# An expert layer's loop: weight sums moved to an earlier stage, a reordered TensorE sequence, products on whole quadrants

### What is the reference?

```python
# layer 0's expert network: 8 heads (s), 64 experts each (m), best 4 per token and head
z = einsum('nd,sdr->nsr', xf, P)                    # r = 16
scores = einsum('nsr,smr->nsm', z, C)
topv, topi = top_k(scores, 4)
w = softmax(topv)
h = gelu(einsum('nsr,nskrh->nskh', z, W1[topi]) + b1[topi])   # 32 hidden values per expert
yl = einsum('nskh,nskhr->nskr', h, W2[topi]) + b2[topi]
comb = einsum('nskr,nsk->nsr', yl, w)
out = gelu(comb @ G1 + g1b) @ G2 + g2b

# layer 1's last network: weights rounded to -1, 0, 1 in steps of their mean size
def weight_quant(w):
    scale = 1.0 / maximum(mean(abs(w)), EPS_Q)
    return clip(round(w * scale), -1, 1) / scale
```

### What was edited?

- ScalarE's three `sizes` move from the loop's second half to the end of layer 0's attention. The pack `ffn`, which they read, is loaded before W1 and not after it. The two products that total them and DVE's four small operations on the totals move ahead of layer 0's expert network.
- The dummies in the loop's second half go; others change in number (the 8 and 2 ahead of the loop become 6, 7 become 4 ahead of norm 1, one each is added after norm 0's two transposes, 20 become 24 near the end).
- Half of fill 1 is issued before the first turning. The second half's turnings of weights, and its first fills, are issued earlier; the turning of the shares and the second half's biases go to the end.
- DVE weighs both halves before its first multiplication of hidden values.
- W1's products take 32 rows for 17, W2's 32 columns for 16.

```diff
@@ sync
+                load(sp, "ffn")
+                await_pack(sp, "ffn")
                 load_w1(sp, 0)
...
-                load(sp, "ffn")
-                await_pack(sp, "ffn")
                 load(sp, "attention1")
@@ tensor
                     norm0.tensor(pe, p)
+                    stay_warm(1, 7)
...
                 await_pack(pe, "choice")
-                stay_warm(7, 7)
+                stay_warm(4, 7)
+                pe.wait_ge(sums_cleared, 2)
+                pe.wait_ge(w_measured, 3)
+                nc.tensor.matmul(ps[:, 0, 0:2], all_ones[:, :], w_sums[:, 0:2], start=True, stop=False,
+                                 skip_group_check=True)
+                nc.tensor.matmul(ps[:, 0, 0:1], all_ones[:, :], w_sums[:, 2:3], start=False, stop=True,
+                                 skip_group_check=True).then_inc(w_totalled, 1)
...
-                def fill(f):
-
-                    if f >= 1:
+                def fill(f, heads=range(HH), done=h_done):
+
+                    if f >= 2:
                         pe.wait_ge(gelu_done, ops_through(2 * f - 2))
...
-                    for c, j in places(k):
-                        rows = slice(QUAD * j, QUAD * j + ROWS1)
+                    for c, j in [(c, j) for c, j in places(k) if j in heads]:
+                        rows = slice(QUAD * j, QUAD * (j + 1))
...
-                        last = nc.tensor.matmul(ps[QUAD * j:QUAD * j + R_, 7, h * NT:(h + 1) * NT],
-                                                held["W2"][:, u * R_:(u + 1) * R_], hidden[:, at:at + NT], start=False,
+                        last = nc.tensor.matmul(ps[QUAD * j:QUAD * (j + 1), 7, h * NT:(h + 1) * NT],
+                                                held["W2"][:, u * R_:u * R_ + QUAD], hidden[:, at:at + NT], start=False,
...
+                pe.wait_ge(w_scaled, 2)
                 fill(0)
-                stay_warm(8, 5)
+                fill(1, (0, 1), h_ahead)
+                pe.wait_ge(e_copied, HALVES)
+                stay_warm(6, 7)
                 turn_weights(0)
                 turn_weights(1)
                 await_pack(pe, "experts")
                 await_pack(pe, "w2")
-                stay_warm(2, 5)
-                fill(1)
+                pe.wait_ge(wt_copied[0], 1)
+                turn_weights(2)
+                pe.wait_ge(gelu_done, 1)
+                fill(1, (2, 3))
                 biases(0)
                 fill(2)
+                pe.wait_ge(wt_copied[1], 1)
+                turn_weights(3)
                 second(0)
                 fill(3)
-                turn_weights(2)
                 second(1)
                 fill(4)
-                pe.wait_ge(wt_copied, 3)
-                turn_weights(3)
                 second(2)
                 fill(5)
+                fill(6)
+                second(3)
+                fill(7)
+                second(4)
+                second(5)
+                for f in range(FILLS + 2, 2 * FILLS):
+                    fill(f)
+                    if f < 2 * FILLS - 1:
+                        second(f - 2)
                 biases(1)
                 turn_shares()
-                second(3)
-                for f in range(FILLS, 2 * FILLS):
-                    fill(f)
-                    if FILLS + 2 <= f:
-                        pe.wait_ge(s_copied, 1)
-                        stay_warm(3 if f < 2 * FILLS - 1 else 2, SHARES_BANK)
-                    second(f - 2)
-                second(2 * FILLS - 2)
-                second(2 * FILLS - 1)
-                (the two products with w_sums, moved)
+                for f in range(2 * FILLS - 3, 2 * FILLS):
+                    second(f)
...
-                stay_warm(20, 3)
+                stay_warm(24, 3)
@@ scalar
                 attn0.scalar(act, values0)
+                sizes(0, held["w_in"][:, 0, :], w_q[0][:, 0, :])
+                sizes(2, held["w_in"][:, 1, :], w_q[0][:, 1, :])
+                sizes(1, held["w_out"].rearrange("p a n -> p (a n)"), w_q[1][:, :, :].rearrange("p a n -> p (a n)"))
...
-                    act.wait_ge(h_done, FILLS * h + r // 2 + 1)
+                    if o == 2:
+                        act.wait_ge(h_ahead, 1)
+                    else:
+                        act.wait_ge(h_done, FILLS * h + r // 2 + 1)
...
-                    if o in (7, 9):            (copy of turned weights 2 and 3)
+                    if o in (2, 4):
...
-                    if o == 12:                (copy of the shares: now after the loop)
-                    if o == 14:                (sizes, also at 16 and 18: moved)
@@ vector
                 copy_weights(0)
+                weigh(1)
                 copy_weights(1)
-                dve.wait_ge(wt_copied, 2)
-                for o in range(3):
-                    apply_weights(o)
-                weigh(1)
-                for o in range(3, 6):
+                dve.wait_ge(wt_copied[0], 2)
+                for o in range(OPS):
                     apply_weights(o)
                 dve.wait_ge(best_exp_ready, 1)
                 (sum and reciprocal of best_exp, as before)
-                for o in range(6, OPS):
-                    apply_weights(o)
-                dve.wait_ge(wt_copied, PAIRS)
+                dve.wait_ge(wt_copied[1], 2)
                 for o in range(OPS, 2 * OPS):
                     apply_weights(o)
```

More of the change, by code:

```diff
@@ L446, in program @@
         share_steps, s_turned, s_copied = sem("share_steps"), sem("shares_turned"), sem("shares_copied")
-        w_turned, wt_copied = sem("weights_turned"), sem("weights_copied")
+        w_turned, wt_copied = sem("weights_turned"), [sem(f"weights_copied{h}") for h in range(HALVES)]
+        h_ahead = sem("hidden_product_ahead")
         h_done, gelu_done, mult_done = sem("hidden_product"), sem("hidden_gelu"), sem("hidden_weighted")
@@ L741, in fill @@
                                                 zq[rows, h, 0:NT], start=True, stop=True)
-                    last.then_inc(h_done, 1)
+                    last.then_inc(done, 1)
                 def turn_weights(q):
@@ L771, in biases @@
                 def biases(h):
-                    pe.wait_ge(wt_copied, 2 * h + 2)
+                    pe.wait_ge(wt_copied[h], 2)
                     if h == 0:
@@ L933, in _, with sizes @@
                 attn0.scalar(act, values0)
+                def sizes(column, w, rounded):
+                    await_pack(act, "ffn")
+                    act.wait_ge(sums_cleared, 1)
+                    nc.scalar.activation(rounded, w, ACT.Abs,
+                                         accum_out=w_sums[0:w.shape[0], column:column + 1]).then_inc(w_measured, 1)
+                sizes(0, held["w_in"][:, 0, :], w_q[0][:, 0, :])
+                sizes(2, held["w_in"][:, 1, :], w_q[0][:, 1, :])
+                sizes(1, held["w_out"].rearrange("p a n -> p (a n)"), w_q[1][:, :, :].rearrange("p a n -> p (a n)"))
                 act.wait_ge(o0_classed, 1)
@@ L955, in _ @@
                 preload(ACT.Gelu_apprx_tanh, 1)
[L957 to L962, removed]
                 for o in range(2 * OPS):
                     h, r, bank, (at, width, banks, run) = shape_of(o)
-                    act.wait_ge(h_done, FILLS * h + r // 2 + 1)
+                    if o == 2:
+                        act.wait_ge(h_ahead, 1)
+                    else:
+                        act.wait_ge(h_done, FILLS * h + r // 2 + 1)
                     nc.scalar.activation(hidden[:, at:at + width].rearrange("p (b n) -> p b n", b=banks),
                                          ps[:, bank:bank + banks, 0:run], ACT.Gelu_apprx_tanh).then_inc(gelu_done, 1)
-                    if o in (7, 9):
-                        q = 2 + (o - 7) // 2
+                    if o in (2, 4):
+                        q = 2 + (o - 2) // 2
                         act.wait_ge(w_turned, q + 1)
                         nc.scalar.copy(wt[:, 2 * q:2 * q + 2, :].rearrange("p s t -> p (s t)"),
[L973 to L984, removed]
+                                       ps[:, WBANK[q], 0:2 * NT]).then_inc(wt_copied[q // 2], 1)
+                act.wait_ge(s_turned, 1)
+                nc.scalar.copy(shares[:, :, :].rearrange("p h t -> p (h t)"),
+                               ps[:, SHARES_BANK, 0:HALVES * NT]).then_inc(s_copied, 1)
                 act.wait_ge(g1_done, 1)
@@ L1074, in _ @@
                 dve.wait_ge(sentinels, 1)
+                dve.wait_ge(w_totalled, 1)
+                for k, size in enumerate((E * 2 * FF, E * FF)):
+                    nc.vector.tensor_scalar(w_step[:, k:k + 1], ps[:, 0, k:k + 1], 1.0 / size, Q_EPS, ALU.mult,
+                                            ALU.max).then_inc(w_scaled, 1)
+                dve.wait_ge(w_scaled, 2)
+                nc.vector.reciprocal(w_inv[:, :], w_step[:, :]).then_inc(w_scaled, 1)
+                nc.vector.tensor_scalar(w_unit[:, :], w_step[:, :], 1.0 / 127.0, None, ALU.mult).then_inc(w_scaled, 1)
                 dve.wait_ge(z_done, 2)
```

(5 more changed lines are left out.)

### What does the profiler show before the change?

One profiled execution on the slowest core, in us unless ns is written; L12 is line 12 of the kernel. 1 busy time (PEld: TensorE's weight loads), 2 busy tenths in 40 slices (PEclk: granted clock), 3 DMA queues, 4 the chain that ended last, 5 costly groups with the idle time before them and its releaser, 6 DMA issues.

```text
span 118.0 us, 3369 instructions; the slowest of 8 cores (116.9 to 118.0 us)
## 1 busy us (share of the span) xinstructions
PE 98.4 (83%) x1455; PEld 66.5 (56%) x1469; DVE 68.8 (58%) x176; ACT 56.7 (48%) x106; POOL 34.3 (29%) x52
## 2 busy tenths in 40 slices
PE   6819699987799999889999799977999668999931
PEld 1507299754496465567866556643957246544321
DVE  5002602476403719899974978747227975776981
ACT  5000510635306238978747999264063234758620
POOL 8501388000000006605000000003999995003000
PEclk9999999999999999999999999999999999999997
DMA  3998153637336293760000000000000000000001
GB/s 71 217 253 314 40 186 103 258 108 253 111 94 267 67 387 160 266 254 6 0 6 6 3 0 6 0 0 0 8 0 6 0 0 6 0 0 3 0 0 38
DMA packets 2487, 10.31 MB, mean 87 GB/s; under 512 B 536, under 2 KB 1064, under 8 KB 1832
## 3 DMA queue, kind: packets, MB, share of 16 engines
q1 hardware_dynamic: 2472, 10.09, 25.6%
HBM read 9.98 MB, written 0.11 MB: 86 GB/s over the span
## 4 chain that ended last, share of the span: by engine, by line
PE 53%; DVE 22%; ACT 12%; DMA 6%; issue 4%; SPq 1%; DVEq 0%
PE banks L740 8%; PE banks L570 6%; DMA x_and_tok_w<-in_emb_dram 6%; PE banks L788 6%; PE banks L667 6%; PE banks L698 4%; ACT hidden L967 3%; PE banks L650 3%; PE banks L850 3%; PE banks L225 3%; PE banks L752 3%; DVE a_probs L297 2%; DVE a_row_sum L285 2%; ACT a_probs L276 2%; PE banks L633 2%
## 5 line engine op out<-in xcount | busy, mean ns | idle before, releaser
L570 PE MATMUL banks<-zeros 128*128 128x512 bf16 x112 | 29.7, 390 | 3.2 <-issue 1.6
L1117 DVE TENSOR_TENSOR hidden<-hidden,weights_by_expert 128x864 f32<-128x864 f32 (+1 forms) x22 | 21.4, 1029 | 3.8 <-ACT hidden L967 3.7
L967 ACT ACTIVATE hidden<-banks 128x864 f32<-128x864 f32 (+1 forms) x22 | 18.0, 865 | 4.2 <-PE banks L740 4.0
L570 PEld LDWEIGHTS banks<-zeros 128*128 128x128 bf16 x126 | 11.3, 100 | 12.8 <-issue 1.5
L740 PE MATMUL banks<-z_by_head,w_by_row 17*128 17x144 f32 x256 | 11.2, 300 | 1.4 <-ACT hidden L967 1.4
L1329 POOL TENSOR_SCALAR pack_ffn_f<-pack_ffn_f,w_inverse 128x192 f32<-128x192 f32 (+1 forms) x6 | 4.2, 720 | 26.7 <-DVE ln_xn L113 26.7
L579 ACT ACT_TABLE_LOAD x9 | 11.5, 1283 | 0.9 <-PEq L1525 0.7
L740 PEld LDWEIGHTS banks<-z_by_head,w_by_row 17*128 17x128 f32 x256 | 8.6, 184 | 4.6 <-ACT hidden L967 3.8
L788 PE MATMUL banks<-hidden,pack_w_f 128*16 128x144 f32 x256 | 9.9, 288 | 0.0
L1311 POOL TENSOR_TENSOR expert_exp<-expert_scores,best 128x320 f32<-128x320 f32 x2 | 1.5, 730 | 25.0 <-ACT expert_scores L947 24.8
L788 PEld LDWEIGHTS banks<-hidden,pack_w_f 128*16 128x16 f32 x256 | 6.3, 96 | 2.7 <-issue 1.3
(11 more groups left out here) (177 smaller groups left out, 171.1 us busy)
## 6 DMA issues: line engine op xcount, KB each, us to landing
w_by_row<-in_w_dram SPq DMA_DIRECT2D x2, 1024.0 KB, 6.0
pack_ffn_f<-in_pack_ffn_f_dram SPq DMA_DIRECT2D x1, 1760.0 KB, 7.7
pack_attention_f<-in_pack_attention_f_dram SPq DMA_DIRECT2D x1, 1452.5 KB, 6.3
pack_w_f<-in_pack_w_f_dram SPq DMA_DIRECT2D x1, 1024.0 KB, 6.4
pack_qkv_f<-in_pack_qkv_f_dram SPq DMA_DIRECT2D x1, 594.0 KB, 8.3
pack_sums_f<-in_pack_sums_f_dram SPq DMA_DIRECT2D x1, 592.0 KB, 9.7
pack_choice_f<-in_pack_choice_f_dram SPq DMA_DIRECT2D x1, 512.0 KB, 3.6
x_and_tok_w<-in_emb_dram SPq DMA_DIRECT2D x1, 504.0 KB, 7.3
```

The source lines that it names most:

```text
L570: nc.tensor.matmul(ps[:, bank, :], zeros[:, 0:128], zeros[:, :], start=True, stop=True)
L967: nc.scalar.activation(hidden[:, at:at + width].rearrange("p (b n) -> p b n", b=banks), ps[:, bank:bank + banks, 0:run], ACT.Gelu_apprx_ta ...
L1117: nc.vector.tensor_tensor(own, own, weights, ALU.mult).then_inc(mult_done, 1)
```

### How fast was the old version?

| | us |
|---|---|
| time, median of 3 runs | 119.97 (119.94 to 120.54) |
| the profiled execution's own time | 119.79 |
| its span, slowest core (2) | 118.0 |
| spans of the 8 cores | 116.9 to 118.0 |

### What was predicted before the run?

The prediction took the expert loop to be bound by fills and GELUs in turn, slowed in its second half by sums and dummies. It summed 119.97 - 3.0 + 0.2 to about 117.2 us, range 116.1 to 118.6.

### Did it help?

Faster: a run takes 2.8% less time than it did.

| | before | after |
|---|---|---|
| time, median, us | 120.25 (119.94 to 124.18, 4 runs) | 117.82 (116.80 to 122.41, 4 runs) |
| undisturbed runs, us | 119.94, 119.97, 120.54 | 116.80, 116.89 |
| ratio after to before, 95% interval | | 0.9719 [0.9658, 0.978] |
| first turning of weights to the start of `combined`, each of 8 cores, us | 28.50 | 25.80 to 25.82 |
| `combined` to the end, us | 41.5 (41.8 on one core) | 41.5 |

The change makes the kernel 2.8% faster, 2.2 to 3.4% by the interval. Two of the four later executions had a single core held up (116.9 and 120.6 us beside 114 to 115 us), which is why the median stands above the times of the undisturbed ones.

A forecast was written before the change was run, and what follows sets the result against it.

The forecast's parts named there:

- The loop gains about 3.0 us: Expert loop, 48 us to `combined` at 76.5: `combined` was expected near 73.5 us, a gain of 3.0 us.
- Three turns from 2.6 to 2.0 us, 1.8 us: Loop's second half: taking ScalarE's three sums out returns three turns from 2.6 to 2.0 us, 1.8 us.
- The second half begins 1.7 us sooner: Loop's second half: with turnings, biases and shares moved, its first GELU starts at about 60.9 us, not 62.61.
- Something given back at the end: Loop's end: VectorE's 20 multiplications, 20.1 us, hardly idle; after the last, TensorE still has a second product and a half.
- a ring of fill and GELU: Loop's first half: fill 1.0 us, GELU freeing the next fill's banks 0.9 us; two GELUs per turn of 2.0 us.
- sums and dummies as both inside the ring: Loop's second half: ScalarE's sums (1.05 us and more each) and TensorE's dummies stretch turns to about 2.6 us.
- The sums fit into ScalarE's idle time ahead of the copy of OT: Before ScalarE's copy of OT: sums need about 3.6 us, find 3.77 us idle, and just fit if `ffn` has landed.
- The dummies between norm 0's transposes cost 0.1 to 0.2 us: Between norm 0's transposes: the added dummies cost 0.1 to 0.2 us.
- The whole quadrants should cost nothing: Loop's W1 and W2 products: widening to whole quadrants is free, as a product's time is that of its 144 columns.
- The strongest way to no gain: Loop: wide W2 products take 0.05 us for 0.036 each over 256, adding 3.6 us; time about 120.7 us.

### Why the time fell, and where the prediction was right and wrong

The main cause: the expert loop, from its first turning of weights to the product `combined`, takes 25.80 us for 28.50, 2.70 us less on every core. Nothing else in the trace became shorter by the change (37.0 us from the embedding to the loop and 41.5 us behind the loop, in both). The ratio of the whole times, 0.9719 [0.9658, 0.978], is 2.6 to 4.1 us of 120, which holds these 2.70 us; its middle, 3.4 us, is larger, and where in these few executions the other 0.7 comes from is not shown. About half of the 2.70, 1.43 us, comes from taking ScalarE's sums and TensorE's dummies out of the second half, and 1.27 us from the order: with the order of before put back, and nothing else, the loop took 27.07 us. What lets the gain stand is a third part, W1's products on 32 rows: with W1's products alone back on 17 rows the kernel took 126.17 us.

A "fill" is below a group of 24 products of W1 in the loop, a "turn" the time from one fill to the next in the second half, with two GELUs of ScalarE in it; a "quadrant" is a group of 32 of TensorE's rows.

**The loop gains about 3.0 us: right in kind, 2.70 us measured.** Its three terms were each too large, and their errors partly cancelled. With 0.2 us of cost elsewhere that did not come, the forecast of 2.8 us in all lies within 0.1 us of the 2.70; that closeness is luck.

- *Three turns from 2.6 to 2.0 us, 1.8 us.* Measured 1.42: the GELU that opens the second half and the one eight operations later start 9.57 us apart before (62.61 and 72.18 us) and 8.15 us after (60.15 and 68.30). The turns after are 2.03 to 2.06 us, as forecast, but the last of the three before was only 2.37 us long on ScalarE, as the sum in it is 0.86 us and not 1.05; the others were 2.59 and 2.58.
- *The second half begins 1.7 us sooner.* Measured 1.34: its first GELU came 14.61 us after the first turning and comes 13.27 us after it. The forecast had 11.9 us from the first GELU of the loop to this one (49 to 60.9 us), and it took 12.35 (47.80 to 60.15). A piece that turned out dear is the split fill: the 12 products on two quadrants take 0.93 us, and a whole fill of 24 on four quadrants 0.95. The second part of the split fill stands on the chain. If it had been taken to cost half a fill, that is about 0.5 us by an estimate from these two times, enough for the miss; the forecast does not write its working out.
- *Something given back at the end, 0.5 us by the sum of 3.0.* Measured 0.07: from the start of the same late GELU to `combined` 4.32 us before (72.18 to 76.50) and 4.39 after (68.30 to 72.69). TensorE works through the end without a gap, with the biases and shares that were moved there (0.37 and 0.69 us) and 56 second products (1.77 us), and VectorE is done before it, at 71.92 us. The forecast had VectorE's last operation and the second products behind it as the bound. What it did not count was that the last dummies, 0.54 us of TensorE's chain before, went from there.

The forecast also called the whole first half a ring of fill and GELU. The chain of the kernel before runs through TensorE alone from 54.05 us to the second half's first GELU at 62.61, with fills, turnings, second products, biases and shares; it was TensorE's work that had to move, and with the order of before put back the second half's first GELU came 14.62 us after the first turning again.

The forecast named sums and dummies as both inside the ring, but credited the 1.8 us to taking out the sums. The runs show that this alone does not shorten the turns: with the sums out and the dummies alone back in the changed kernel the loop took 28.04 us (turns of 2.57 us, TensorE's), with the sums alone back 27.24 us (turns of 2.58 us, ScalarE's). In the turns of the kernel before each hid behind the other.

**The sums fit into ScalarE's idle time ahead of the copy of OT: right.** They took 3.01 us there, less than the 3.6 forecast, since each sum's read-out (0.19 us) overlaps the end of it, and they left 0.86 us of the 3.77. The pack they read had landed about 7 us before.

**The dummies between norm 0's transposes cost 0.1 to 0.2 us: wrong, they cost nothing.** From `h` to the first product of the next stage core 2 took 3.58 us before and after, and from `h` to the first turning every core took 37.0 us in both.

**"The whole quadrants should cost nothing": right on the cost, and blind to what they are for.** A W2 product took 289 ns for 288, and with both widths back as before the loop took 25.78 us on the cores that kept their clock. But by giving the width no further part in the sum the forecast implied that the change would be as fast without it. With W1's products on 17 rows, the granted clock of one or two cores in each profiled execution fell from 1.00 to 0.50, 1.2 GHz for 2.4, at about 59 us, and the loop took 35.45 and 35.62 us there for 25.8. Such a core has a mean clock of 0.902 to 0.904 over the span and took 123.5 to 124.8 us. Seven of nine executions with 17 rows (both products narrow, or W1's alone) had one or more, and one of the seven had still slower cores, down to a mean clock of 0.741 and up to 136.4 us; in those that were not profiled, that the fall lay in the loop is inferred from these two numbers. None of 24 executions of the kernels with 32 rows had one, and with W2's products narrow and W1's on 32 rows the kernel took 117.38 us.

The 32 rows do not keep the clock everywhere. In three of the 24 executions the lowest core stood at 0.953 to 0.958. In a profiled one of the 24 (the sums back in the loop) a core at 0.969 was at 0.50 from 36 to 40 us, ahead of the loop, and its loop took the same time as on the others; where the three lost theirs no trace shows.

Before the fall in the loop the engine had just been idle for 0.8 us, waiting for the GELUs that end the first half (3.05 us busy out of 4.00 in that stretch). The kernel with 32 rows is idle there too, with 3.07 busy out of 4.00, and keeps its clock, so the gap alone does not explain the fall. The kernel before used 17 rows as well, but its TensorE was busy for 4.00 of these 4.00 us, and it had the dummies later; its lowest core stood at 0.938 in 4 of 19 executions and above 0.97 in the others. Whether it is the gap, the missing dummies or both that let the clock fall with 17 rows was not tried.

The Trainium skill ("TensorE: Matmul & The Clock Gate", Part 1) says that the gate which follows the engine's activity passes one of two levels of its clock and none between. The trace agrees: stretches of the fallen cores show 0.50 and 1.00, and another value (0.87, 0.64) only where the clock fell or came back inside one. The same page, in Part 3 on packing small products, says that products in distinct groups of 32 rows run at the same time. The trace agrees: 24 products on four quadrants take 0.95 us, 12 on two take 0.93.

The strongest way to no gain that was named, W2's wide products at 0.05 us for 0.036, did not come: the groups' busy time is 9.7 us for 9.9.

### What carries over to other kernels?

Where two engines each fill the same turn (here ScalarE with its side job and TensorE with its dummies, 2.6 us each), taking the extra work from one of them leaves the turn as long as it was; work out the turn of each engine and take both out together. Before dummies go, ask what else keeps the clock in that stretch, and give small products the whole group of 32 rows, zeros included: it cost nothing here and decided between medians of 117 and 126 us. Where a batch of products must be split, give each part all four quadrants: here 12 products on two quadrants took as long as 24 on four (0.93 and 0.95 us), and 8 on four took 0.53. A split over all four was not run.

### What did the runs show of the hardware that was not expected?

- In the expert loop the clock granted to TensorE depended on how many rows W1's products used, at the same busy time (3.05 and 3.07 of 4.00 us ahead of the fall): 17 of each 32 rows let it fall to 0.50 on single cores, not the same ones in each execution, and 32 of 32 did not. W2's columns, 16 or 32 of a quadrant, made no difference.
- Once at 0.50, the clock stayed there from 60 to 80 us, though TensorE was busy for all of that time (4.00 of every 4.00 us), with W1's 17-row products and W2's 128-row products by turns. It was back only behind the loop: the stretch from 80 to 84 us shows 0.64, with `combined` starting at 82.4. The last thing that the engine did before was 3.54 us of W2's products alone.
- Half as many products on half the quadrants take as long as all of them: 0.93 against 0.95 us.
